# First attention of a two-layer block: maxima folded into a second set of scores with keys on the partitions

**Profile.** How to read it: one execution, slowest core, us unless ns; L and a number is a source line. 1 busy time by engine, 2 the same in 40 slices (tenths; PEclk the granted TensorE clock), 3 DMA queues, 4 the chain that set the end, 5 groups by cost and what they waited for, 6 DMA issues and landing times. The chain is left out here.

```text
span 1820.8 us, 43782 instructions
## 1 busy us (share of the span) xinstructions
PE 1660.9 (91%) x15290; PEld 1365.5 (75%) x15290; DVE 1283.0 (70%) x2638; ACT 1065.9 (59%) x2303; POOL 522.3 (29%) x501
## 2 busy tenths in 40 slices
PE   4788888887899999869999999999999999989998
PEld 3666666665688888748888888888888888868665
DVE  5999999995634443467877778787778787766333
ACT  3677777774322322357777777777777777656222
POOL 2666776672300000011111111111111111116566
PEclk9899999997899999989999999999999999999999
DMA  5000000001300000050000000000000000013442
GB/s 170 6 7 6 4 6 6 6 2 51 139 1 0 0 0 0 7 169 16 14 9 14 14 14 14 14 7 14 14 14 14 14 7 15 7 36 136 139 120 81
DMA packets 68030, 59.69 MB, mean 33 GB/s; under 512 B 16762, under 2 KB 63998, under 8 KB 67328
## 3 DMA queue, kind: packets, MB, share of 16 engines
q1 hardware_dynamic: 62688, 46.26, 8.9%
q0 software_dynamic: 5280, 12.61, 2.1%
HBM read 42.03 MB, written 18.65 MB: 33 GB/s over the span
## 5 line engine op out<-in xcount | busy, mean ns | idle before, releaser
L1439 POOL TENSOR_TENSOR c_pn<-c_prob,c_rden 128x256 f32<-128x256 f32 x128 | 78.6, 614 | 644.6 <-DVE c_rden L1385 644.6
L1256 PE MATMUL c_b_out<-c_wm,c_pc 128*128 128x256 f32 x1536 | 215.5, 289 | 0.1
L1364 DVE TENSOR_REDUCE c_ssq<-c_sq 128x4 f32<-128x512 f32 x256 | 169.5, 680 | 52.6 <-ACT c_sq L1295 42.8
L1206 PE MATMUL c_b_q<-c_wq,c_xT 128*128 128x512 f32 x768 | 202.6, 399 | 0.0
L1256 PEld LDWEIGHTS c_b_out<-c_wm,c_pc 128*128 128x128 f32 x1536 | 189.9, 188 | 11.8 <-issue 0.2
L1206 PEld LDWEIGHTS c_b_q<-c_wq,c_xT 128*128 128x128 f32 x768 | 146.0, 190 | 35.6
L1308 ACT ACTIVATE c_qkT<-c_b_t,c_gain 128x512 f32<-128x512 f32 x128 | 88.0, 688 | 107.7 <-PE c_b_t L1217 107.7
L841 ACT ACTIVATE b_sg<-b_gate 128x512 f32<-128x512 f32 x64 | 38.3, 598 | 191.4 <-PE b_gate L779 191.2
L616 POOL TENSOR_TENSOR a_probT<-a_probT_f,a_probT 128x1024 f16<-128x1024 f32 x64 | 136.6, 2135 | 11.7 <-ACT a_probT L396 11.7
L1217 PE MATMUL c_b_t<-ident_sb,c_qk 128*128 128x128 f32 x1024 | 133.8, 273 | 5.7 <-DVE c_qk L1369 5.6
L1382 DVE TENSOR_REDUCE c_den<-c_prob 128x4 f32<-128x256 f32 x128 | 53.8, 420 | 102.1 <-ACT c_prob L1316 102.1
(11 more groups left out here) (289 smaller groups left out, 4262.5 us busy)
## 6 DMA issues: line engine op xcount, KB each, us to landing
expert_rows_in<-blank_row SPq DMA_DIRECT2D x39, 128.5 KB, 2.7
d_ring<-expert_rows_in SPq DMA_DIRECT2D x39, 128.5 KB, 2.3
x_sb<-in_x SPq DMA_DIRECT2D x4, 1024.0 KB, 8.8
c_ctx_k<-in_ctx SPq DMA_DIRECT2D x64, 64.0 KB, 2.3
token_base<-x_sb SPq DMA_DIRECT2D x8, 512.0 KB, 3.0
a_ctx<-in_ctx SPq DMA_DIRECT2D x32, 64.0 KB, 1.8
next_weights<-in_L_xattn_Wo SPq DMA_DIRECT2D x1, 2048.0 KB, 8.5
next_weights<-in_L_xattn_Wq SPq DMA_DIRECT2D x1, 2048.0 KB, 12.8
```

What stands on the lines that cost most here:

```text
L1206: mm = pe.matmul(b_q[:, :], xT[a][:, k * P:(k + 1) * P], wq[b][:, k, cols], start=(m == 0), stop=(m == 3 * KD - 1))
L1256: mm = pe.matmul(b_out[:, 0:D], pc[a][:, ch.c % 2, h, :], wm[b][:, ch.c * CH + h, :], start=(ch.c == 0 and h == 0 and m == 0), stop=(ch.c ...
L1364: dve.tensor_reduce(ssq[:, i * CH:(i + 1) * CH], sq[:, i, :].rearrange("p (h d) -> p h d", d=HD1), AX.X, ALU.add).then_inc(s["ssq_done"], 1)
L1439: pool.tensor_tensor(pn[:, :, :], prob[:, ch.c % 2, :, :], rden[:, :].unsqueeze(2).broadcast_to([P, CH, SEQ]), ALU.mult).then_inc(s["pn_do ...
```

**Old kernel.**

| what | value |
|---|---|
| time, median of three | 1826.91 us |
| profiled execution: its time / its span | 1822.66 / 1820.8 us |
| TensorE busy over the span | 1660.9 us (91%) |
| VectorE | 1283.0 us (70%) |
| ScalarE | 1065.9 us (59%) |
| GpSimd | 522.3 us (29%) |
| first attention, from 120 to 360 us: ScalarE's copy of the stacked queries, one | 589 ns |
| the same: GpSimd's low part of the probabilities, one | 2135 ns |

**Task.**

```python
q = (layernorm(x) @ Wq).reshape(b, n, 32, 8)
k, v = jnp.split(ctx @ Wkv, 2, axis=-1)          # each reshaped to (b, n, 32, 8)
q = apply_axial_rope(q, pos_map)
k = apply_axial_rope(k, ctx_pos_map)
logits = jnp.einsum('bqhd,bkhd->bhqk', q, k) / sqrt(8)
w = jax.nn.softmax(logits, axis=-1)
attn = jnp.einsum('bhqk,bkhd->bqhd', w, v)
x = x + attn.reshape(b, n, 256) @ Wout + bout
```

**Modification.** The maximum is no longer subtracted by VectorE. Its negative, divided by 32768, is written as a high and a low f16 part into the fourth slot of the split queries; the keys hold 32768 in the same slot. The queries are then stacked and copied a second time, and a second set of scores is made with keys on the partitions, already shifted by the maximum, in banks `b_r`. The exponential reads those banks, and the transposes of the probabilities and one ScalarE copy go away. The first scores use 24 of every 32 rows. First and second scores are issued in turns on different row groups. Probabilities of two heads stand side by side on the free axis of one value product, with keys of both sequences on the partitions; the values and the output projection change their order with it, and the projection writes its two row halves with separate matmuls. The divisions go by row halves of the head instead of the sequence. The f16 queries are split so that GpSimd subtracts half as many columns for them. Some steps of ScalarE, VectorE and GpSimd trade places.

```diff
@@ PE
             def project_values(t, slot):
...
-                for b in range(2):
-                    for hp in range(2):
-                        mm = pe.matmul(b_vo[hp * SEQ:(hp + 1) * SEQ, b * P:(b + 1) * P], cT[:, b * SEQ:(b + 1) * SEQ],
-                                       wv[:, hp, :], start=True, stop=True)
-                mm.then_inc(s["v_done"], 1)
+                pe.matmul(b_vo[:, 0:D], xcT[:, slot, KD * P:KD * P + P], wv[:, :], start=True, stop=True).then_inc(s["v_done"], 1)
             def stack_heads(t, slot, h):
...
-                have(pe, s["sub_done"], 2 * t + h)
+                have(pe, s["max_done"], 2 * t + h)
+            def stack_shifted(t, slot, h):
+                n = 2 * t + h + 1
+                have(pe, s["shift_set"], n)
+                have(pe, s["exp_done"], n - 1)
+                for g in range(GL):
+                    a = HH * h + 4 * g
+                    mm = pe.transpose(b_r[:, g * (P // 2):(g + 1) * (P // 2)].bitcast(F16), halves[:, slot, 0, a:a + 4, :, :], id16[:, :])
+                mm.then_inc(s["again_done"], 1)
+            def scores(h, rows):
+                for j in rows:
...
+                            mm = pe.matmul(b_s[seq, at:at + SEQ], qst[h][32 * j:32 * j + HOT, g, seq],
+                                           kst[h][32 * j:32 * j + HOT, g, seq], start=True, stop=True)
+            def shifted_scores(h, rows):
+                for j in rows:
...
+                            mm = pe.matmul(b_r[seq, at:at + SEQ], kst[h][32 * j:32 * j + 32, g, seq],
+                                           shq[h][32 * j:32 * j + 32, g, seq], start=True, stop=True)
+            def both_scores(t, h, t_r, h_r):
+                n, m = 2 * t + h + 1, 2 * t_r + h_r + 1
+                if real(t):
+                    have(pe, s["q_used"], n)
+                    have(pe, s["k_used"], n)
+                if real(t_r):
+                    have(pe, s["again_used"], m)
+                if real(t):
+                    scores(h, (0, 2)).then_inc(s["s_front"], 1)
+                if real(t_r):
+                    shifted_scores(h_r, (1, 3)).then_inc(s["r_front"], 1)
+                if real(t):
+                    have(pe, s["s_front"], n)
+                    scores(h, (1, 3)).then_inc(s["s_done"], 1)
+                if real(t_r):
+                    have(pe, s["r_front"], m)
+                    shifted_scores(h_r, (0, 2)).then_inc(s["r_done"], 1)
-            def transpose_probs(t, h):
-                have(pe, s["exp_done"], 2 * t + h + 1)
-                have(pe, s["pT_high"], 2 * t + h)
-                for i in range(PAIRS):
-                    mm = pe.transpose(b_pT[:, i * P:(i + 1) * P], prob[:, h, 2 * i:2 * i + 2, :], ident[:, :])
-                mm.then_inc(s["pT_done"], 1)
             def project_output(t):
...
-                for h in range(HALVES):
-                    mm = pe.matmul(b_vo[:, D:2 * D], attnT[:, h, :], wout[:, h, :], start=(h == 0), stop=(h == HALVES - 1))
+                for e in range(2):
+                    for b in range(2):
+                        mm = pe.matmul(b_vo[b * SEQ:(b + 1) * SEQ, D:2 * D], attnT[:, b, e * SEQ:(e + 1) * SEQ], wout[:, e, :],
+                                       start=(e == 0), stop=(e == 1))
             def even(t, slot):
...
-                if real(t):
-                    scores(t, 0)
+                both_scores(t, 0, t - 1, 1)
...
-                if real(t - 1):
-                    transpose_probs(t - 1, 1)
             def odd(t, slot):
                 if real(t):
+                    stack_shifted(t, slot, 0)
                     stack_heads(t, slot, 1)
                     project_values(t, slot)
-                    scores(t, 1)
+                both_scores(t, 1, t, 0)
+                if real(t - 1):
+                    weigh_values(t - 1, 1 - slot, 0)
                 if real(t + 2):
                     project_heads(t + 2, slot)
-                if real(t - 1):
-                    weigh_values(t - 1, 1 - slot, 0)
                 if real(t):
-                    transpose_probs(t, 0)
+                    stack_shifted(t, slot, 1)
@@ ACT
+            def copy_shifted(t, h):
+                have(act, s["again_done"], 2 * t + h + 1)
+                have(act, s["r_done"], 2 * t + h - 1)
+                act.copy(shq[h][:, :, :].rearrange("p g n -> p (g n)"), b_r[:, 0:BANK // 2].bitcast(F16)).then_inc(s["again_used"], 1)
             def exponent(t, h):
-                have(act, s["sub_done"], 2 * t + h + 1)
-                act.activation(prob[:, h, :, :], prob[:, h, :, :], ACT.Exp, scale=...).then_inc(s["exp_done"], 1)
-            def whole_probs(t, h):
-                have(act, s["pT_done"], 2 * t + h + 1)
-                have(act, s["pT_used"], 2 * t + h - 1)
-                act.copy(probT_f[:, h, :], b_pT[:, :]).then_inc(s["pT_whole"], 1)
+                have(act, s["r_done"], 2 * t + h + 1)
+                have(act, s["p_split"], 2 * t + h - 1)
+                act.activation(probT_f[:, h, :], b_r[:, :], ACT.Exp, scale=...).then_inc(s["exp_done"], 1)
             def high_probs(t, h):
+                have(act, s["exp_done"], 2 * t + h + 1)
                 have(act, s["o_done"], 2 * t + h - 1)
-                act.copy(probT[:, h, 0, :, :], b_pT[:, :].rearrange("p (i n) -> p i n", i=PAIRS)).then_inc(s["pT_high"], 1)
+                act.copy(probT[:, h, 0, :], probT_f[:, h, :]).then_inc(s["p_high"], 1)
             def even(t, slot):
+                if real(t - 1):
+                    copy_shifted(t - 1, 1)
                 if real(t):
                     copy_queries(t, 0)
-                if real(t - 1):
-                    exponent(t - 1, 1)
                 if real(t - 3):
                     copy_output(t - 3)
                 if real(t - 1):
-                    high_probs(t - 1, 0)
-                if real(t + 1):
-                    high_heads(t + 1, 1 - slot)
-                if real(t - 1):
-                    whole_probs(t - 1, 1)
+                    exponent(t - 1, 1)
+                    high_probs(t - 1, 1)
             def odd(t, slot):
                 if real(t):
+                    copy_shifted(t, 0)
                     copy_queries(t, 1)
                 if real(t + 2):
                     copy_inputs(t + 2, slot)
-                if real(t):
-                    exponent(t, 0)
-                if real(t - 1):
-                    high_probs(t - 1, 1)
+                if real(t + 1):
+                    high_heads(t + 1, 1 - slot)
                 if real(t):
                     spread_values(t, slot)
-                    whole_probs(t, 0)
+                    exponent(t, 0)
+                    high_probs(t, 0)
@@ DVE
-            def shift_scores(t, h):
+            def find_maximum(t, slot, h):
                 n = 2 * t + h + 1
                 have(dve, s["s_done"], n)
...
                 have(dve, s["max_done"], n)
-                have(dve, s["pT_done"], n - 2)
-                dve.tensor_tensor(prob[:, h, :, :], sc, mx[:, h, :].unsqueeze(2).broadcast_to([P, HH, SEQ]), ALU.subtract).then_inc(s["sub_done"], 1)
+                top = mx[:, h, :]
+                high, low = (shift_of_heads(slot, h, part) for part in range(2))
+                dve.tensor_scalar(high, top, -1.0 / SHIFT, None, ALU.mult).then_inc(s["shift_high"], 1)
+                have(dve, s["shift_high"], n)
+                dve.scalar_tensor_tensor(out=low, in0=top, scalar=-1.0 / SHIFT, in1=high, op0=ALU.mult, op1=ALU.subtract).then_inc(s["shift_set"], 1)
             def even(t, slot):
                 if real(t - 1):
                     low_values(t - 1, 1 - slot)
+                if real(t - 2):
+                    divide(t - 2, slot, 0)
                 if real(t):
                     copy_keys(t, 0)
-                if real(t - 2):
-                    divide(t - 2, slot, 0)
                 if real(t + 1):
                     rotate(t + 1)
                 if real(t):
-                    shift_scores(t, 0)
+                    find_maximum(t, slot, 0)
             def odd(t, slot):
                 if real(t - 3):
                     add_residual(t - 3)
-                if real(t + 3):
-                    normalise(t + 3, 1 - slot)
+                if real(t - 2):
+                    divide(t - 2, slot, 1)
                 if real(t):
                     copy_keys(t, 1)
                 if real(t - 3):
                     row_stats(t - 3)
-                if real(t - 2):
-                    divide(t - 2, slot, 1)
+                if real(t + 3):
+                    normalise(t + 3, 1 - slot)
                 if real(t):
-                    shift_scores(t, 1)
+                    find_maximum(t, slot, 1)
@@ POOL
             def low_probs(t, h):
-                have(pool, s["pT_high"], 2 * t + h + 1)
-                have(pool, s["pT_whole"], 2 * t + h + 1)
```

(145 more changed lines are left out.)

15 lines of the change are left out of this document (3 added, 12 removed).

**Outcome.** New time over old: 1.026, so slower.

The changed kernel takes 1873.52 us (median of four, 1871.41 to 1874.83), against 1825.86 us before: 1.026 times as long, interval 1.024 to 1.028. It is slower by 48 us. Its profiled span is 1873.0 us.

What follows compares the result with a forecast made beforehand. TensorE was to bound the kernel: 10.2 us busy plus 0.5 us waiting per half, about 11.2 us a tile instead of 12.0. Saving 0.8 us on 32 tiles, 26 us, gave 1801 us, range 1783 to 1824.

Steps and rivals of the forecast that it cites:

- four small VectorE operations: VectorE, per tile: four operations on 16 columns replace two subtractions of 1.225 us, priced at 1.0 us together; VectorE 9.9 us.
- TensorE becoming the tighter engine: Steady stretch: TensorE goes from 10.0 to 10.2 us busy a tile, above VectorE's 9.9 us.
- The second scores: TensorE, per tile: 64 small score matmuls added, 2 x 0.89 us, less overlap 1.6 us.
- the sum that was forecast: TensorE's busy time a tile: 10.0 - 2.1 + 0.5 + 1.6 + 0.2 = 10.2 us.
- The projection in two column halves: TensorE's output projection: twice as many matmuls, in column halves that largely run side by side, adding 0.2 us.
- The wait for the maximum that should vanish: TensorE's 0.91 us standstill until the subtraction is through: weighing and projecting would fill more than maximum and followers take.
- The wait in front of the scores: TensorE before each pair of score sets: ScalarE makes two copies in sequence instead of one, 0.5 us waiting per half.
- The opposite case that was named: TensorE: column halves in sequence, 1.1 us more; longer chain holds 1.3 instead of 1.0 us; 1846 us; slower 0.12.

**Why the prediction was wrong.**

The forecast was 1801 us, faster than before; the kernel took 1873.5 us and was slower. One price, that of four small VectorE operations, was wrong enough to turn the sign. TensorE's work and its waits were mis-sized as well, in opposite directions. A half below is one of the two groups of 16 heads of a tile, and times by the tile are from 120 to 360 us.

- **What made it slower: a 16-column VectorE operation that waits for GpSimd.** The change takes two subtractions of 1.225 us a tile from VectorE and puts four small operations in their place, which were priced at 1.0 us together by the reciprocals (0.247 us each). This was the step that failed. The reciprocals read PSUM, and the new operations read SBUF. The second of each pair, a `scalar_tensor_tensor` with both inputs in SBUF, had a median of 2.073 us, where 0.229 us was its shortest. The four cost 4.5 us a tile on average (79.2 us over 17.5 tiles), so VectorE got work added: it was busy for 12.9 us of a tile of 13.7 us, where 9.9 us had been forecast, and stayed the tight engine. Each long one ended about 0.09 us after GpSimd's 2.13 us subtraction of the probabilities. Starting that subtraction only once the small operation was through, with all work kept, brought the operation to 0.230 us and the kernel from 1873.5 to 1798.5 us. Cutting the GpSimd subtraction into four gave 0.62 us for the operation and 1814.5 us; leaving the operation out gave 1789.2 us.
- **What the traces bear out of the mechanism.** It isn't VectorE's work at large that waits: the old subtraction, with one input in PSUM, took 1.23 us beside the same GpSimd instruction (242.36 us in the lines below), and the reduction out of PSUM stayed at 1.22 us in both kernels. The Trainium skill says in "SBUF — State Buffer", section "Who interferes with whom", that VectorE and GpSimd share a pair of ports which is an exclusive lock, and that a VectorE instruction with two SBUF inputs contends with a GpSimd instruction that reads SBUF. By that rule a 16-column operation that finds a GpSimd instruction running would last until that one ends, as it does here (the operation ended at 243.76 us, GpSimd's instruction at 243.68 us). The runs show that the operation waits for GpSimd's instruction; no run separates the ports from anything else that the two engines may share.
- **The clue was in the kernel before.** Its normalisation of 256 columns, SBUF to SBUF on VectorE, took 0.993 us on average and over the whole span between 0.403 and 1.278 us. These are its row (shortest, median and longest in ns), and the timeline around one of them, with GpSimd's instruction last:

```profile
L489 DVE TENSOR_SCALAR a_xln<-x_sb,mv,rstd x32: 403/959/1278, 13.4 to 375.3; 128x256 f32 x24, 128x256 f32<-128x256 f32 x8
```

```profile
242.36 1.23 DVE L518 TENSOR_TENSOR a_prob<-b_s,a_mx 128x1024 f32<-128x1024 f32 x1
243.83 0.95 DVE L489 TENSOR_SCALAR a_xln<-x_sb,mv,rstd 128x256 f32 x1
...
242.51 2.13 POOL L616 TENSOR_TENSOR a_probT<-a_probT_f,a_probT 128x1024 f16<-128x1024 f32 x1
```

All twenty normalisations from 120 to 360 us ended 0.14 to 0.16 us after this GpSimd subtraction (244.78 and 244.64 us for the one shown). After the change none of them falls under GpSimd's work, and the mean is 0.397 us. A spread of three times for one shape pointed to the same wait; it went unread, and the change gave these 0.6 us a tile back.

- **TensorE becoming the tighter engine: wrong, and mis-sized.** It was forecast to be busy for 10.2 us a tile. With the shift written by the reduction itself, at nearly full clock, it was 8.5 us, and VectorE and ScalarE were as busy. The second scores had been given 1.6 us a tile. At full clock both sets together, 64 matmuls in turns on different row groups, took 0.87 us from their first start to the next group of work, and the 32 of the one set before took 0.72 us:

```profile
252.17 0.79 PE L269 MATMUL b_s<-a_k,a_q 32*64 32x64 f16 x32 [0.81 <-ACT a_q L383]
252.89 0.43 PE L297 MATMUL b_vo<-ident_sb,a_attn 128*128 128x128 f32 x2
```

So the second set cost about 0.3 us a tile. With that in its place, the sum that was forecast comes to 10.0 - 2.1 + 0.5 + 0.3 + 0.2 = 8.9 us. Some of the 10.0 us it started from was half clock: a query projection of the kernel before took 2.08 us at a granted clock of 0.50, and 1.11 us at 1.00 in the kernel after.

- **The projection in two column halves: right that they run side by side.** The forecast gave it 0.2 us more. At full clock eight matmuls took 1.08 us, against 1.13 us for four before. The 1.98 us in the changed kernel's trace is half clock (granted 0.50), not halves in a row.
- **The wait for the maximum that should vanish: it came out larger.** It was 0.9 us a tile before (17.8 us over 20 tiles) and 2.0 us after (35.0 us over 17.5 tiles), behind the long operation. With GpSimd's subtraction started later it was all but gone, 2.9 us over 21.5 tiles, so this step holds once the small operations are short.
- **The wait in front of the scores: too low, and its reason half right.** It was put at 0.5 us a half for ScalarE's two copies. It was 26.6 us over 35 halves, 0.8 us each, nearly all of it ended by VectorE's key copy, which now stands behind the division in program order. With GpSimd's subtraction started later it was 0.9 us a half. The kernel of 1769.2 us, whose reduction writes the shift, still has 0.8 us a half (36.3 us over 47), of which the key copy ended 19.1 us and ScalarE's copies 15.7 us. Moving the key copy back was not tried.
- **The opposite case that was named** had TensorE's halves in a row and a longer chain, 1846 us. It found the side and not the reason: no rival asked what else uses SBUF while a small operation runs.

That the kernel with the clash removed lands at 1798.5 us, near the forecast 1801 us, is partly luck. Its tile took 11.2 us, as forecast, and VectorE was busy for 9.8 us of it, against 9.9; but TensorE was busy for 9.1 us instead of 10.2, and stood still for 2.1 us instead of 1.0. How much of the gap between 0.87 and 0.96 in granted clock, from 240 to 360 us, was a result of TensorE's waiting and how much it cost by itself was not tried.

**What to carry to other kernels.**

Price a small operation by where its operands lie and by what GpSimd does at that moment, not by its columns: on the path from one engine to the next, a tiny operation with two SBUF inputs cost nearly a whole GpSimd instruction here, 2.07 us of 2.13. Look at the shortest, median and longest time of each line; a spread of three for one shape, as in 0.403 to 1.278 us, is a reason to look at what runs beside it. Where such an operation must stay, start GpSimd's long instruction after it, cut that instruction up, or let an operation that reads PSUM, such as the reduction, write the result in the form that is wanted; that kernel took 1769.2 us, but it left the low part of the shift out.

**What the runs showed of the hardware that was not expected.**

- A VectorE operation with one tensor input, from SBUF to SBUF, is held as well: the scaling of 16 columns took 0.41 us instead of 0.2 and ended 0.06 us after a GpSimd instruction (248.19 and 248.13 us). Because it is let go at a boundary between two GpSimd instructions, the operation behind it met nearly the whole of the next one, a median of 2.07 us out of 2.13.
- GpSimd's own instruction isn't lengthened by the clash, in which it had started first: 2.127 us on average with it, 2.130 us without. Cut in four it takes 2.55 us for the same columns.
- Small matmuls of two score sets on different row groups, issued in turns, started about 14 ns apart on average (0.87 us for 64), against 22 to 23 ns for one set issued row group by row group (0.72 us for 32), both at a granted clock of 1.00.
